# Attention scores of both heads in the two row halves of TensorE's array, without stacking DMAs

## The diff under test

The projection leaves both heads' q (or k) in one tile of 128 rows, 64 per head. These are now rounded and subtracted straight into the score operands, and each head's matmuls use its 64 rows. Scores come per tile of both heads, with three products (q high k high, q low k high, q high k low); the fourth (q low k low) is left out. VectorE copies the second fill of each odd unit. The order of all queues is written anew: in stage_c the MLP pieces move by one unit, the last one of a block into the block after; GpSimd's and the expert part's orders shift as well.

```diff
-            def scores(n, par, u):
...
-                for low in range(2):
-                    for kh in range(2):
-                        last = nc.tensor.matmul(sc[h][:, kh * HALF:(kh + 1) * HALF], qst[par][h][:, low, qt * P:(qt + 1) * P],
-                                                kst[par][h][:, kh * HALF:(kh + 1) * HALF], start=low == 0, stop=low == 1)
-                last.then_inc(scores_ready, 1)
+            def scores(n, par, t):
+
+                if t == 0:
+                    pe.wait_ge(lo_done, QK * n + 3)
+                if t == TILES // 2:
+                    pe.wait_ge(lo_done, QK * (n + 1))
+                after(pe, exp_done, UNITS * n + HEADS * t)
+                for kh in range(2):
+                    for ql, kl in ((0, 0), (1, 0), (0, 1)):
+                        for h in range(HEADS):
+                            rows = slice(h * DH, (h + 1) * DH)
+                            last = nc.tensor.matmul(sc[h][:, kh * HALF:(kh + 1) * HALF], qst[par][0][rows, ql, t * P:(t + 1) * P],
+                                                    qst[par][1][rows, kl, kh * HALF:(kh + 1) * HALF],
+                                                    start=(ql, kl) == (0, 0), stop=kl == 1)
+                            if kh == 1 and kl == 1:
+                                last.then_inc(scores_ready, 1)
...
+        def qk_part(par, i, low):
+
+            return qst[par][1 - i // 2][:, low, i % 2 * HALF:(i % 2 + 1) * HALF]
...
-            def stack(n, par, i):
...
-                for h in range(HEADS):
-                    for low in range(2):
-                        src, to = parts[i % 2][h * DH:(h + 1) * DH], slice(low * DH, (low + 1) * DH)
...
-                        sp.dma_start(dst.bitcast(F32), src.bitcast(F32)).then_inc(stacked[i % 2], 16)
...
             def round_hi(n, i):
 
                 act.wait_ge(proj_drained, A_FILLS * n + 3 + i)
-                after(act, stacked[i % 2], stacked_by(n, i))
-                nc.scalar.copy(parts[i % 2][:, 0, :], qkf[i % 2][:]).then_inc(hi_done, 1)
+                after(act, scores_ready, UNITS * (n - 1))
+                nc.scalar.copy(qk_part(n % 2, i, 0), qkf[i % 2][:]).then_inc(hi_done, 1)
...
-                after(dve, stacked[i % 2], stacked_by(n, i))
-                nc.vector.tensor_tensor(parts[i % 2][:, 1, :], qkf[i % 2][:], parts[i % 2][:, 0, :].bitcast(F32), ALU.subtract).then_inc(lo_done, 1)
+                nc.vector.tensor_tensor(qk_part(n % 2, i, 1), qkf[i % 2][:], qk_part(n % 2, i, 0).bitcast(F32),
+                                        ALU.subtract).then_inc(lo_done, 1)
```

```diff
+DVE_FILLS = {t_fill(n, 2 * t + 1, 1) for n in range(BLOCKS) for t in range(TILES)}
...
+            def copy_probs(n, t):
+
+                k = t_fill(n, 2 * t + 1, 1)
+                dve.wait_ge(pv_filled, k + 1)
+                nc.vector.tensor_copy(ptile(n, t)[:, 1, 4:8, :],
+                                      pvbank(k)[:].rearrange("p (k c) -> p k c", c=P)).then_inc(pt_drained, 1)
```

The order of TensorE in a block, and of ScalarE:

```diff
                     transpose_probs(n, u, 0)
                     transpose_probs(n, u, 1)
-                    if u + 2 < UNITS:
-                        scores(n, par, u + 2)
-                    elif has_a:
-                        scores(n + 1, 1 - par, u + 2 - UNITS)
+                    if u % 2 == 0 and u + 2 < UNITS:
+                        scores(n, par, u // 2 + 1)
+                    elif u % 2 == 0 and has_a:
+                        scores(n + 1, 1 - par, 0)
+                    if u >= 2 and u % 2 == 0:
+                        attend(n, par, u // 2 - 1)
+                    elif u == 0 and has_c:
+                        attend(n - 1, 1 - par, TILES - 1)
...
                     copy_probs(n, u, 0)
-                    if u in N2 and has_c:
-                        norm2_full(n - 1, N2.index(u))
-                    if u + 1 < UNITS:
-                        exps(n, par, u + 1)
-                    elif has_a:
-                        exps(n + 1, 1 - par, u + 1 - UNITS)
+                    if u % 2 == 0:
+                        copy_probs(n, u, 1)
+                        if u > 0:
+                            evacuate(n, u - 1, has_a, has_c)
+                        elif n > 1:
+                            mlp_item(n - 2, "w1", 1, CHUNKS - 1)
                     if has_a and 0 <= u - A_QKV - 1 < QK:
                         round_hi(n + 1, u - A_QKV - 1)
...
+                    if u + 2 < UNITS:
+                        exps(n, par, u + 2)
+                    elif has_a:
+                        exps(n + 1, 1 - par, u + 2 - UNITS)
```

## The program it belongs to

```python
xl = _ln(x, ln1_g, ln1_b)
q = (xl @ wq + bq).reshape(b_, s_, NH, DPH)      # NH = 2, DPH = 64
k = (xl @ wk + bk).reshape(b_, s_, NH, DPH)
v = (xl @ wv + bv).reshape(b_, s_, NH, DPH)
# rotary factors on the first 32 of 64 columns of q and k
q = q / math.sqrt(DPH)
probs = jax.nn.softmax(jnp.einsum('bqhd,bkhd->bhqk', q, k), axis=-1)
att = jnp.einsum('bhqk,bkhd->bqhd', probs, v).reshape(b_, s_, h_)
x = x + att @ wo
xl2 = _ln(x, ln2_g, ln2_b)
hid = xl2 @ w1 + b1
hid = hid * jax.nn.sigmoid(1.702 * hid)
x = x + hid @ w2
...
# after both layers: x = layernorm(x + attn(x)), then x = layernorm(x + ffn(x)),
# ffn: 16 experts of 64, top 4, and a shared one
```

## The kernel as it stood

| | |
|---|---|
| time, median of three | 807.33 us |
| profiled execution, its own time | 807.13 us |
| its span in the profile | 805.3 us |
| PE busy | 740.0 us (92%) |
| PEld busy (weight loads, overlapping PE) | 604.8 us (75%) |
| DVE busy | 539.0 us (67%) |
| ACT busy | 542.5 us (67%) |
| POOL busy | 167.2 us (21%) |
| score matmuls, L324 | 512, 151.3 us busy |
| row maxima, DVE L760 | 128, 156.4 us busy |
| stacking DMAs | 128 |

### Profiler output for the unedited kernel

The page is one execution under the profiler, slowest core; times in us unless marked ns, Lnnn a source line. Parts: engine busy times, 40 slices in busy tenths (PEclk is TensorE's granted clock), DMA queues, the critical chain, the costliest instruction groups (busy, mean ns, idle before and its releaser), DMA issues.

```text
span 805.3 us, 15415 instructions
## 1 busy us (share of the span) xinstructions
PE 740.0 (92%) x5736; PEld 604.8 (75%) x5736; DVE 539.0 (67%) x1315; ACT 542.5 (67%) x1038; POOL 167.2 (21%) x208
## 2 busy tenths in 40 slices
PE   4499999999999999999999999989989998989895
PEld 2377778877887887788788778778757876777774
DVE  4466676487467649656764965766587767787675
ACT  2476687779758777875877787587556745665553
POOL 1010110010011001001100100010344446656464
PEclk9799999999999999999999999999999999999998
DMA  4906003301500420240042026000000000000000
GB/s 127 284 14 153 6 1 81 78 1 35 138 2 2 99 60 4 54 106 27 2 108 50 2 53 184 1 14 15 14 2 1 26 1 27 27 14 1 14 14 27
DMA packets 19882, 37.60 MB, mean 47 GB/s; under 512 B 3040, under 2 KB 3680, under 8 KB 19680
## 3 DMA queue, kind: packets, MB, share of 16 engines
q1 hardware_dynamic: 19808, 36.61, 17.5%
HBM read 9.34 MB, written 2.10 MB: 14 GB/s over the span
## 4 chain that ended last, share of the span: by engine, by line
PE 62%; DVE 18%; ACT 8%; issue 7%; DMA 2%; POOL 1%; SPq 1%; DVEq 0%; ACTq 0%; POOLq 0%
PE sc L324 10%; PE mcb L407 7%; PE sc L478 7%; PE ob L347 7%; PE tb L336 6%; PE ob L336 5%; PE tb L347 4%; PE mcb L401 4%; DVE x L816 3%; PE mab L368 3%; DVE pt L947 2%; ACT prob L583 2%; DVE nmax L760 2%; DVE pt L954 1%; PE mab L372 1%
## 5 line engine op out<-in xcount | busy, mean ns | idle before, releaser
L760 DVE TENSOR_REDUCE nmax<-sc 128x1 f32<-128x1024 f32 x128 | 156.4, 1222 | 137.5 <-PE sc L324 137.3
L324 PE MATMUL sc<-kst,qst 128*128 128x512 f32 x512 | 151.3, 418 | 10.3 <-DMA qst<-parts 10.3
L583 ACT ACTIVATE prob<-sc,nmax 128x1024 f32<-128x1024 f32 x128 | 144.4, 1128 | 17.1 <-DVE nmax L760 17.1
L575 ACT COPY pt<-ob 128x512 f32<-128x512 f32 x128 | 76.2, 595 | 55.6 <-PE ob L336 55.4
L324 PEld LDWEIGHTS sc<-kst,qst 128*128 128x128 f32 x512 | 87.9, 192 | 22.1 <-DMA qst<-parts 10.5
L1205 POOL TENSOR_SCALAR ve<-mv 128x4 f32<-128x4 f32 x32 | 10.1, 317 | 450.9 <-DVE mv L829 380.8
L575 ACT COPY pt<-tb 128x512 f32<-128x512 f32 x128 | 75.8, 592 | 16.7 <-PE tb L336 16.7
L336 PE MATMUL tb<-ident,prob 128*128 128x128 f32 x512 | 80.0, 279 | 3.4 <-ACT prob L583 2.2
L336 PE MATMUL ob<-ident,prob 128*128 128x128 f32 x512 | 79.0, 277 | 3.5 <-ACT att L589 2.6
L478 PE MATMUL sc<-kst,qst 128*128 128x512 f32 x256 | 80.1, 394 | 0.0
L1236 POOL TENSOR_TENSOR qst<-pt,qst 128x512 fp32r<-128x512 f32 x47 | 61.8, 1315 | 77.8 <-ACT qst L725 77.5
(11 more groups left out here) (153 smaller groups left out, 1329.8 us busy)
## 6 DMA issues: line engine op xcount, KB each, us to landing
qst<-parts SPq DMA_DIRECT2D x64, 256.0 KB, 4.7
kst<-parts SPq DMA_DIRECT2D x64, 128.0 KB, 2.3
xn<-x_in SPq DMA_DIRECT2D x8, 256.0 KB, 2.7
out<-pt SPq DMA_DIRECT2D x8, 256.0 KB, 2.0
x<-x_in SPq DMA_DIRECT2D x3, 512.0 KB, 5.9
cw<-c_w SPq DMA_DIRECT2D x2, 515.0 KB, 5.1
tab<-tables SPq DMA_DIRECT2D x1, 1024.0 KB, 8.1
tab<-moe_w SPq DMA_DIRECT2D x2, 512.0 KB, 5.6
```

The lines of the kernel that those rows point to most:

```text
L324: last = nc.tensor.matmul(sc[h][:, kh * HALF:(kh + 1) * HALF], qst[par][h][:, low, qt * P:(qt + 1) * P], kst[par][h][:, kh * HALF:(kh + 1) ...
L575: nc.scalar.copy(ptile(n, u // HEADS)[:, h, 4 * fill:4 * fill + 4, :], pvbank(k)[:].rearrange("p (k c) -> p k c", c=P)).then_inc(pv_draine ...
L583: nc.scalar.activation(prob[h][:], sc[h][:], ACT.Exp, bias=nmax[:, u % 4:u % 4 + 1], accum_out=rowsum[:, par, u:u + 1]).then_inc(exp_done, 1)
L760: nc.vector.tensor_reduce(nmax[:, u % 4:u % 4 + 1], sc[h][:], AX.X, ALU.max, negate=True).then_inc(max_done, 1)
```

## Expected

The prediction took TensorE to bound the attention blocks, busy for 68.42 of 70 us. It summed 807 - 33 (scores) - 11 (start) + 5 (new waits) - 3 (last part) as 761 us, between 746 and 779.

## On the chip

The edit cost 7.2% of the run time.

The changed kernel takes 865.79 us (median, 863.19 to 869.56) against 807.69 us before: ratio 1.0722, 95% interval 1.0681 to 1.0764. It is 58 us slower where 46 us faster was forecast. Its profiled execution took 863.19 us, with a span of 861.1 us.

The account below looks back on a forecast made before the run.

Parts of the forecast that it names:

- What TensorE saves comes off the time, less about 5 us of new waits: Attention blocks: TensorE's savings shorten the time until other engines' queues take over; new waits about 0.5 us per block, 5 in all.
- The sum, 761 us: Whole kernel: 807 before, minus 33 scores, minus 11 start, plus 5 waits, minus 3 last part, given as 761 us.
- Six pairs at 0.255 us, 0.51 us less per tile: Scores: twelve 64-row matmuls in six overlapping pairs take 1.53 us per tile instead of 2.04; 33 us over 64 tiles.
- The start, 11 us: Kernel start: without stacking DMAs, TensorE's 10.32 us idle and the slow first eight score matmuls go, about 11 us.
- The copies on VectorE are off the path: Transpose copies: 38 us move from ScalarE to VectorE, which rises about 5 us per block to some 51, below TensorE.
- The last part gives back 3 us: Last part (experts): its new orders may give back 3 us.
- The strongest way to the other side, 860 us by halves that don't overlap: Scores: if row halves don't overlap, twelve slots per tile instead of eight, 65 us more, about 860 us; slower 0.08.

## Afterwards

### Why the prediction was wrong

**The main cause of the 58 us** is that TensorE waits for PSUM banks (the memory of its results) that are emptied late. In the five middle blocks its gaps grew from 8.8 to 45.2 us, while its score work fell by 19.8 us. Another 21.6 us lie at the transposes of these blocks, by the starts of the matmuls. There some 8 us are later starts of 64-row scores, and in 55 places, against 3 before, a wait follows a group of transposes. The largest single piece is a place in VectorE's in-order queue: with the drains of the projection bank put ahead of the gelus, and nothing else changed, the kernel took 835.5 instead of 865.8 us. With a copy of transposes also put ahead of a normalisation it took 829.5 us, and with ScalarE's copy of the attention ahead of its exponentials as well, 824.0 us. Three moves in two queues gave 42 of the 58 us back.

**Under it lie the new scores with what they force on ScalarE's order.** The kernel before with the new scores, ScalarE's second copy earlier and its exponentials one unit further ahead, and all other orders old, took 847.8 us, 39 us over 808.4. Which part of that edit costs how much was not run; what follows is read from its waits. Issued together, the scores of both heads stand in every second unit only. The odd units lose the group of 1.02 us that used to run while a bank was emptied, and ScalarE's next exponentials need maxima of scores that have just been begun: its wait for the maxima went from 17.1 us (8.5 of them once, at the start) to 106.6 us in the changed kernel and 123.5 us in this one. Whatever stands behind them in the queue is late: the attention's copy alone held the transposes for 33.2 us there (21.4 us for one bank, and 11.8 us for the other), and for 3.5 us before. Taking the wait for the maxima away is not enough: with the exponentials of the changed kernel in their old place and its scores after attend (the product of probabilities and v) that wait was 3.3 us, and the time rose to 938.0 us. I had expected a gain from that, wrongly.

Step by step:

- *What TensorE saves comes off the time, less about 5 us of new waits.* This is the step that failed. From TensorE busy for 68.42 of 70 us I took it that it would stay the limit. But a tight order of four queues is fitted to one sequence of fills and drains, and the new sequence was another one. The new waits were 36 us in five blocks alone. With one of the three score products left out, some 29 us of TensorE's work, the changed kernel still took 860.6 us, only 5.2 us less. In the five middle blocks 18.4 us of work went and 1.6 us of time: 8.7 us went into longer gaps, and some 8 us into a slower pace of the other work, at a mean granted clock of 0.97 against 0.99.
- *The sum, 761 us.* Its terms (807 - 33 - 11 + 5 - 3) add up to 765 us. The slip of 4 us is nothing beside the miss.
- *Six pairs at 0.255 us, 0.51 us less per tile.* Right: 80 units took 83.5 us before, so 2.09 us per tile; after, 1.59 us, 0.50 us less.
- *A cost of the row halves that I left out.* A score group begins 0.53 to 0.59 us after the start of the transposes ahead of it, where it was 0.36 us in the kernel before. That is about 0.2 us per tile, 13 us in 64 tiles, over a third of the gain. The same shows at the output projection, also 64-row work: 0.53 us after transposes. The Trainium skill, TensorEngine Tiling (Array Packing), Key Properties, says that changing the tiling mode drains the engine; the later start agrees with that, by about 0.2 us, though no run here isolates the drain.
- *The start, 11 us.* Right in kind: the first scores begin at 19.0 instead of 28.4 us, 9.4 us. The first scores also ran faster, as forecast: from 20 to 30 us the granted clock was 0.58 before and is 1.00 now. But the first transposes, at 23.35 instead of 33.06 us, are only 9.7 us earlier, since they now wait 2.69 us for the exponentials instead of 1.00.
- *The copies on VectorE are off the path.* Right as a load: with all of them back on ScalarE the kernel took 866.2 us, the same. Their place in VectorE's queue was on the path: one of them put ahead of a normalisation gave 6.0 us.
- *The last part gives back 3 us.* Wrong in sign: it took 8.8 us more, and 231.5 us, near its old 230.0, in the kernel with the old orders. An MLP product of block 6 now lies in it, and TensorE's second MLP matmuls there took 12.3 us from start to start instead of 7.1. The other 3.6 us weren't isolated.
- *The strongest way to the other side, 860 us by halves that don't overlap.* The time is near by chance. The halves do overlap: twelve matmuls take 1.60 us, where one after the other at 0.255 us they would take 3.06.

The Trainium skill, TensorE: Matmul & The Clock Gate, under "Architectural detail: the array is 16× 32×32, not 1× 128×128", calls the queues of ScalarE and VectorE strictly first in, first out. This case's timeline shows what that does: VectorE idle for 1.99 us with a drain ready behind the gelu that it waited for, and TensorE idle for 1.87 us for that drain. The Trainium skill, TensorEngine Tiling (Array Packing), PSUM Bottleneck, says that tiling speeds up TensorE but not the emptying of PSUM. This case's trace agrees: the gaps grew as the scores got cheaper. But the engines that empty the banks were not full, VectorE busy for 51.1 and ScalarE for 48.7 us of a block of 79.1 us; their order was late, and not their pace.

What stays open: the best kernel here is still 15.5 us over before, though its start is 9.6 us earlier. About 9 us are the last part, and 5 us the last block (83.0 against 78.2 us). The middle blocks take 71.6 us against 69.9, with 3.7 us less score work each; the starts of the matmuls put the difference at the transposes (16.4 us per block from their starts to the next, 13.4 before, which holds the later starts at the switches and short waits) and at gaps of 3.8 us per block against 1.8. No run took these apart.

### What to carry to other kernels

When one engine is busy for 98% of a stretch, less work on it is worth its time only if every bank it refills is empty by the new, earlier moment. For each fill, list what its drain stands behind in the draining engine's queue, and what that waits for; a drain behind work that needs another engine's fresh result is the first thing to move. Work that two units shared evenly also serves as the cover of a drain: before lumping it into one of them, count what is left between two fills of the same bank in the other. (This last point is read from the timelines here; no run isolates it.)

### What the runs showed of the hardware that I had not expected

TensorE's granted clock fell during the blocks of the changed kernel; before it was 1.00 in every stretch of 70 us from 100 to 520 us. It went to the lower of its two levels after TensorE had stood still, as here, where the granted clock from 302 to 303 us was 0.50 (timeline of the kernel after):

```profile
301.98 2.08 PE L370 MATMUL mab<-aw,xl 128*128 128x128 f32 x8 [1.84 <-DVE v L813]
...
303.70 1.63 PE L399 MATMUL mcb<-xl2r,w1r 128*128 128x512 f32 x3
```

At the full clock the same three matmuls take 0.96 us:

```profile
309.64 0.96 PE L399 MATMUL mcb<-xl2r,w1r 128*128 128x512 f32 x3
```

Not every such wait brings a fall: after the same wait in the next block, the clock from 380 to 386 us was 1.00:

```profile
381.05 1.16 PE L370 MATMUL mab<-aw,xl 128*128 128x128 f32 x8 [1.84 <-DVE v L813]
```

The block with a fall (clock 0.98) lasted 79.1 us, the next one without (1.00) 77.5 us: 1.6 us on top of the wait. With one score product left out the mean clock was lower still, 0.96 over the kernel against 0.98: where the clock falls, time in which TensorE didn't work costs a second time.
